# Layer two's relation messages of a four-layer graph network: masked operands and one accumulated bank in place of masked products

### What is the reference?

```python
def _L2_gnn_ref(x, W_rel, W_self_w, W_self_b, edge_index, edge_type):
    N, E, D_IN, D_OUT, R = (50000, 12500, 128, 128, 8)
    n = x.shape[0]
    out = x @ W_self_w.T + W_self_b
    src = edge_index[0]
    dst = edge_index[1]
    h = jnp.einsum('nd,rdo->rno', x, W_rel)
    msg = h[edge_type, src]
    agg = jax.ops.segment_sum(msg, dst, num_segments=n)
    deg = jax.ops.segment_sum(jnp.ones_like(dst, dtype=x.dtype), dst, num_segments=n)
    deg = jnp.maximum(deg, 1.0)[:, None]
    out = jax.nn.relu(out + agg / deg)
    return out
...
x = _layernorm(x + _L2_gnn_ref(x, ..., edge_index, edge_type_8), axis=-1)
```

### Which lines change?

The edge types of a group are loaded as a row, broadcast to all 128 partitions. VectorE makes eight copies `xm[r]` of the transposed states, in which the columns of edges of another type are zero. TensorE multiplies each of the four tiles of each copy with its relation's matrix, 32 products, adding the eight relations of a tile in PSUM, so that one bank holds the messages of all four tiles. VectorE copies that bank to `msg`. The pieces move in the step's list: four masks behind the first node unit, four masks, all products, the preparation of the next group and the copy behind the second. GpSimd's split waits for that copy, and the load of a later group's edge types for the masks.

```diff
@@ in setup and program: pat8 and m.relation (the row 0..7) go @@
@@ layers: the order of a step @@
-        rels = [("rel", j, h) for j in range(T) for h in range(2)]
-            2: {1: [("turn", ("msg", 0))], 2: rels[0:2], 3: rels[2:4], 4: rels[4:6], 5: rels[6:8]},
+            2: {1: [("turn", ("msg", 0))], 2: [("mask", 0)], 3: [("mask", 1), ("relmm",), ("prepare",), ("rel",)]},
...
-            if phase > 1 and u == ends[1]:
+            if phase > 2 and u == ends[1]:
                 order += [("prepare",)]
...
-            kinds = [sb(f"kinds{i}", [P, T], I32) for i in range(2)]
-            kindf, kmask = sb("kindf", [P, T]), sb("kmask", [P, T, R])
-            prod = [sb(f"prod{i}", [P, R, D]) for i in range(2)]
+            kinds = [sb(f"kinds{i}", [128, B], I32) for i in range(2)]
+            xm = [sb(f"xm{r}", [128, B]) for r in range(R)]
@@ loads @@
+                    if phase == 2:
+                        until(mask_done, R * (g - 1))
...
-                    sp.dma_start(kinds[par][:, :], kind_v[bass.ds(g, 1), :, :].rearrange("g p t -> (g p) t")).then_inc(ids_in[par], 16)
+                    sp.dma_start(kinds[par][:, :], a["edge_type_8"][bass.ds(B * g, B)].partition_broadcast(128)
+                                 ).then_inc(ids_in[par], 16)
@@ GpSimd's split @@
-                    pool.wait_ge(msg_done, g + 1)
+                    if phase == 2:
+                        pool.wait_ge(mm_read, read(("rel",), g))
+                    else:
+                        pool.wait_ge(msg_done, g + 1)
@@ TensorE @@
-                    elif kind == "rel":
-                        j, h = arg
-                        pe.wait_ge(t_copied, read(("msg", 0), g))
-                        bank = product(g, ("rel", j, h))
-                        nc.tensor.matmul(bank[0:P, :], xT[("msg", 0)][:, j * P:(j + 1) * P],
-                                         m.wrel[:, 4 * h:4 * h + 4, :].rearrange("p r n -> p (r n)"),
-                                         start=True, stop=True).then_inc(mm_done, 1)
+                    elif kind == "relmm":
+                        bank = product(g, ("rel",))
+                        for j in range(T):
+                            for r in range(R):
+                                if j == 0:
+                                    pe.wait_ge(mask_done, R * g + r + 1)
+                                last = nc.tensor.matmul(bank[0:P, j * D:(j + 1) * D], xm[r][:, j * P:(j + 1) * P],
+                                                        m.wrel[:, r, :], start=(r == 0), stop=(r == R - 1))
+                        last.then_inc(mm_done, 1)
@@ VectorE, in "same": the cast of kinds and the making of kmask go @@
@@ VectorE @@
+                    elif kind == "mask":
+                        if arg[0] == 0:
+                            dve.wait_ge(t_copied, read(("msg", 0), g))
+                            if not (isinstance(g, int) and g == 0):
+                                dve.wait_ge(mm_done, count(prods, ("rel",), g - 1))
+                        for r in range(4 * arg[0], 4 * arg[0] + 4):
+                            nc.vector.scalar_tensor_tensor(xm[r][:, :].rearrange("q (t p) -> q t p", t=T),
+                                                           kinds[par][:, :].rearrange("q (p t) -> q t p", t=T), float(r),
+                                                           xT[("msg", 0)][:, :].rearrange("q (t p) -> q t p", t=T),
+                                                           ALU.is_equal, ALU.mult).then_inc(mask_done, 1)
                     elif kind == "rel":
-                        j, h = arg
-                        item = ("rel", j, h)
-                        bank = bank_of(item)[0:P, :].rearrange("p (r n) -> p r n", r=4)
-                        dve.wait_ge(mm_done, count(prods, item, g))
...
-                        nc.vector.tensor_tensor(prod[j % 2][:, 4 * h:4 * h + 4, :], bank,
-                                                kmask[:, j, 4 * h:4 * h + 4].unsqueeze(2).to_broadcast([P, 4, D]),
-                                                ALU.mult).then_inc(mm_read, 1)
-                        if h == 1:
...
-                            ins = nc.vector.tensor_reduce(msg[:, j, 0:D], prod[j % 2][:, :, :].rearrange("p r n -> p n r"),
-                                                          mybir.AxisListType.X, ALU.add)
-                            ins.then_inc(msg_done if j == T - 1 else msg_part, 1)
+                        dve.wait_ge(mm_done, count(prods, ("rel",), g))
+                        dve.wait_ge(dd.sum_mm, g)
+                        nc.vector.tensor_copy(msg[:, :, 0:D], bank_of(("rel",))[0:P, :].rearrange("p (t n) -> p t n", t=T)
+                                              ).then_inc(mm_read, 1)
```

More of the change, by code:

```diff
@@ L135, in setup @@
         pat = sb("pat", [P, T], I32)
-        pat8 = sb("pat8", [P, R], I32)
         loaded, raw_in, rows_in = sem("loaded"), sem("raw_in"), sem("rows_in")
@@ L177, in _ @@
             nc.gpsimd.iota(pat[:, :], pattern=[[P, T]], base=N, channel_multiplier=1).then_inc(made, 1)
-            nc.gpsimd.iota(pat8[:, :], pattern=[[1, R]], base=0, channel_multiplier=0).then_inc(made, 1)
-            pool.wait_ge(made, 7)
+            pool.wait_ge(made, 6)
             nc.gpsimd.affine_select(out=m.ident[:, :], in_=m.ident[:, :], compare_op=ALU.not_equal, fill=1.0,
@@ L196, in _ @@
             link(nc.vector.memset(m.eps[:, :], EPS))
-            dve.wait_ge(made, 10)
+            dve.wait_ge(made, 9)
             link(nc.vector.tensor_copy(m.sink[:, :], pat[:, :]))
-            link(nc.vector.tensor_copy(m.relation[:, :], pat8[:, :]))
             link(nc.vector.memset(m.corr[:, :], 0.0))
@@ L214, in _ @@
             pe.wait_ge(raw_in, 48)
-            pe.wait_ge(made, 10)
+            pe.wait_ge(made, 9)
             for i in range(3):
@@ L1024, in layers @@
         msg_done, msg_part = sem("msg_done"), sem("msg_part")
+        mask_done = sem("mask_done") if phase == 2 else None
         logit_mm, gate_arg, gate_exp = sem("logit_mm"), sem("gate_arg"), sem("gate_exp")
@@ L1029, in layers @@
         banks = Banks(m, K, mm_read)
-        src_v, dst_v, kind_v = (a[k].rearrange("(g p t) -> g p t", t=T, p=P) for k in ("src", "dst", "edge_type_8"))
+        src_v, dst_v = (a[k].rearrange("(g p t) -> g p t", t=T, p=P) for k in ("src", "dst"))
         xq = a["x"].rearrange("(g p q r) n -> q g p (r n)", p=P, q=Q, r=T)
@@ L1377, in copy @@
                 if not (isinstance(g, int) and g == 0):
-                    user = job[1] if job[0] != "msg" else ("z",) if phase == 3 else prods[-1]
-                    act.wait_ge(mm_done, count(prods, user, g - 1))
+                    if phase == 2 and job[0] == "msg":
+                        act.wait_ge(mask_done, R * g)
+                    else:
+                        act.wait_ge(mm_done, count(prods, ("z",) if job[0] == "msg" else job[1], g - 1))
                 nc.scalar.copy(xT[job][:, :], m.pt[(par * J + k) % 2][:, 0:B]).then_inc(t_copied, 1)
@@ L1534, in step @@
                     if kind == "same":
[L1535 to L1542, removed]
                         dve.wait_ge(ids_in[par], nth(IDS, g, par))
@@ L1568, in step @@
                         prepare(g + 1, 1 - par)
-                    elif kind == "rel":
-                        j, h = arg
-                        item = ("rel", j, h)
-                        bank = bank_of(item)[0:P, :].rearrange("p (r n) -> p r n", r=4)
-                        dve.wait_ge(mm_done, count(prods, item, g))
[L1574 to L1578, removed]
-                        nc.vector.tensor_tensor(prod[j % 2][:, 4 * h:4 * h + 4, :], bank,
-                                                kmask[:, j, 4 * h:4 * h + 4].unsqueeze(2).to_broadcast([P, 4, D]),
-                                                ALU.mult).then_inc(mm_read, 1)
-                        if h == 1:
-                            dve.wait_ge(mm_read, read(item, g))
-                            if j == 0:
-                                dve.wait_ge(dd.sum_mm, g)
-                            ins = nc.vector.tensor_reduce(msg[:, j, 0:D], prod[j % 2][:, :, :].rearrange("p r n -> p n r"),
-                                                          mybir.AxisListType.X, ALU.add)
-                            ins.then_inc(msg_done if j == T - 1 else msg_part, 1)
@@ L1719, in program @@
         m.corr = sb("corr", [128, 2])
-        m.relation = sb("relation", [P, R])
         m.hb = [sb(f"hb{i}", [128, B]) for i in range(2)]
```

### What did one profiled run look like?

How to read it: one execution, slowest core, us unless ns; L and a number is a source line. 1 busy time by engine, 2 the same in 40 slices (tenths; PEclk the granted TensorE clock), 3 DMA queues, 4 the chain that set the end, 5 groups by cost and what they waited for, 6 DMA issues and landing times. The chain is left out here.

```text
span 4353.2 us, 69307 instructions
## 1 busy us (share of the span) xinstructions
PE 2576.1 (59%) x17108; PEld 2040.2 (47%) x17108; DVE 2594.7 (60%) x9368; ACT 2002.2 (46%) x5105; POOL 2519.0 (58%) x1839
## 2 busy tenths in 40 slices
PE   2687885666566667646777777746666564222221
PEld 1455553444466666645556555535555554212121
DVE  2466563333377777758888888846666664343432
ACT  1344443333378888864444445535555553122221
POOL 1788886666323333345555555446666663678786
PEclk8899887888789899988988989977777776556555
DMA  8776664554366666654545444434444441222221
GB/s 289 178 162 160 162 160 105 153 151 146 99 170 163 164 153 163 162 118 104 116 109 116 106 112 109 96 70 101 93 93 95 90 99 31 61 66 62 66 62 45
DMA packets 483395, 518.12 MB, mean 119 GB/s; under 512 B 283057, under 2 KB 393414, under 8 KB 468141
## 3 DMA queue, kind: packets, MB, share of 16 engines
q1 hardware_dynamic: 220866, 410.45, 32.7%
q0 software_dynamic: 262400, 106.37, 15.5%
HBM read 253.89 MB, written 261.26 MB: 118 GB/s over the span
## 5 line engine op out<-in xcount | busy, mean ns | idle before, releaser
L1204 POOL DMA_INDIRECT l_ga<-table,l_ids x600 | 732.2, 1220 | 294.6 <-issue 249.4
L1388 ACT ACTIVATE all_xb<-all_xb,l_bias,l_rstd 125x128 f32<-125x128 f32 x1600 | 658.8, 482 | 357.8 <-DVE l_bias L1529 357.3
L1218 POOL DMA_INDIRECT table<-l_sums,l_rows x200 | 401.1, 2006 | 569.9 <-issue 374.9
L1388 ACT ACTIVATE l_xo<-l_xo,l_bias,l_rstd 125x128 f32<-125x128 f32 x800 | 329.4, 482 | 529.7 <-DVE l_bias L1529 529.5
L1322 PE MATMUL pm<-all_row,all_ones 128*125 128x512 bf16 x600 | 276.7, 461 | 310.7 <-ACT l_xT L1380 231.2
L1218 POOL DMA_INDIRECT table<-l_sums,l_lidx x100 | 199.6, 1996 | 319.5 <-issue 263.2
L1380 ACT COPY l_xT<-pt 128x500 f32<-128x500 f32 x575 | 321.0, 577 | 100.9 <-PE pt L1299 91.8
L1555 DVE BATCH_NORM_STATS2 l_st<-all_xb 125x6 f32<-125x128 f32 x1600 | 347.7, 280 | 0.0
L1402 ACT ACTIVATE l_logv<-l_mv,all_eps 125x4 f32<-125x4 f32 x600 | 171.0, 285 | 383.7 <-DVE l_mv L1560 382.8
L1299 PE MATMUL pt<-all_ident,l_emb 125*128 125x125 f32 x200 | 48.1, 421 | 455.6 <-DVE l_emb L1482 455.6
L1560 DVE BATCH_NORM_AGGREGATE l_mv<-l_st 125x2 f32<-125x6 f32 x2400 | 228.9, 157 | 116.7 <-DVE l_st L1555 73.6
(11 more groups left out here) (229 smaller groups left out, 7077.7 us busy)
## 6 DMA issues: line engine op xcount, KB each, us to landing
table<-all_zero SPq DMA_DIRECT2D x100, 1031.2 KB, 7.1
l_xs<-state SPq DMA_DIRECT2D x100, 448.0 KB
state<-l_xo SPq DMA_DIRECT2D x75, 448.0 KB
hidden<-p_dhid SPq DMA_DIRECT2D x100, 250.0 KB
all_hb<-hidden SPq DMA_DIRECT2D x100, 250.0 KB
p_dx<-in_x SPq DMA_DIRECT2D x25, 896.0 KB
all_xb<-in_x SPq DMA_DIRECT2D x100, 224.0 KB
out<-all_xb SPq DMA_DIRECT2D x100, 224.0 KB
```

Source lines behind the costliest of these rows:

```text
L1204: pool.indirect_dma_start(out=ga[par][:, k, :], out_offset=None, in_=m.table[phase - 1][:, :], in_offset=index(ids[par][:, k:k + 1].bitcas ...
L1218: pool.indirect_dma_start(out=m.table[phase][:, :], out_offset=index(at), in_=sums[par][:, j, :], in_offset=None, compute_op=ALU.add).then ...
L1388: last = nc.scalar.activation(o[:, j, :], o[:, j, :], ACT.Identity, bias=bias[:, n, j:j + 1], scale=rstd[:, n, j:j + 1])
```

### How fast was the old version?

| what | value |
|---|---|
| median of three runs | 4361.53 us |
| profiled execution, its time | 4354.89 us |
| profiled execution, its span | 4353.2 us |
| mean granted TensorE clock | 0.813 |
| VectorE busy | 2594.7 us (60%) |
| TensorE matmuls busy | 2576.1 us (59%) |
| GpSimd busy | 2519.0 us (58%) |
| ScalarE busy | 2002.2 us (46%) |

### Faster or slower?

Slower: a run takes 1.2% more time than it did.

The kernel became slower: 4414.68 us median (4408.29 to 4419.51, four runs) against 4361.58 us, a ratio of 1.0123 with a 95% interval of 1.0107 to 1.0139. The forecast was 4282 us, with 4235 to 4330 as its range.

A forecast was written before the change was run, and what follows sets the result against it. VectorE was taken to bound layer two's 25 steps: 7.9 us less work, about 4 us new wait and 0.7 us for the clock make 32.0 us a step, saving 80 us, 4361.5 to about 4282 us. Range 4235 to 4330.

The forecast's parts named there:

- the engine in front: In layer two's steps of 35.2 us, VectorE fills most of a step and TensorE waits for its masked products.
- VectorE loses 7.9 us of work a step: Layer two's steps: products, reductions and small mask of 13.4 us go; masks of 4.8 us and a 0.7 us copy come.
- about 4 us of new wait for the products: Before VectorE's bank copy: 64 TensorE instructions, 8.3 us at full clock, come after the eighth mask, only partly hidden.
- 0.7 us for a lower TensorE clock: Added per step because idle TensorE may run part of the products at 1.92 us for eight instructions, not 1.04.
- the key comparison: Price row for VectorE's masks: four comparisons with the same strided integer operand take 2.41 us, so eight masks 4.8 us.
- 6.6 us before it binds: GpSimd's loop idles 13.94 us before the scatter here, 7.34 us in layer three; some 6.6 us a step can go.
- The way in which the prediction let the kernel end slower: All products at the lower clock, 15.4 us; 13 us wait for 7.9 saved, 5 us more a step, 4487 us; chance 0.08.

### Why was the prediction wrong?

The prediction took VectorE for the engine in front. It said that VectorE loses 7.9 us of work a step, that about 4 us of new wait for the products and 0.7 us for a lower TensorE clock come back, and that a step therefore falls from 35.2 to 32.0 us. Measured: 2.4 us less work, 4.6 us more idle time, and a step of 37.4 us. The wait had about its forecast size; the step of the prediction that failed is the saving of work.

**The price of a mask was too low, and this was enough to turn the sign.** The prediction priced the eight masks at 4.8 us by the key comparison, which reads an integer row with the same step of four words at 0.60 us. The eight masks took 7.8 us. When the masks read the types contiguously, and nothing else changed (each edge is then masked by the type of another edge, so this kernel prices the read and does not compute the layer), four took 2.42 us instead of 3.87, the forecast price, and the kernel took 4323.9 us: 38 us faster than before instead of 53 us slower, and inside the forecast range of 4235 to 4330. So the main cause of the miss is the strided read of the edge types in the masks, 3.0 us a step. Why the same step costs a mask 0.37 us while the comparison took 0.60 us in all is not shown: the comparison has one tensor operand and writes bf16, a mask has two and writes f32, and no run separates these. The Trainium skill (SBUF — State Buffer, section "Door 1: The DMA port swizzle") says that consecutive accesses to one 16-byte line run at full bandwidth and that each crossing to a new line pays. The step here is 16 bytes, and the masks agree, at 0.97 against 0.60 us; whether the comparison pays too, no run shows.

**Other work on VectorE grew as well.** Of the missing 5.5 us of saving (7.9 less 2.4), 3.0 are the masks. Four groups grew beside them: scaling the gathered rows from 1.66 to 2.13 us a step (33.2 / 20 and 40.4 / 19), the small bias instruction from 1.25 to 1.76 us (24.4 / 19.5 and 32.5 / 18.5), the key comparisons from 2.42 to 2.74 us (48.4 / 20 and 49.4 / 18) and the cast of the keys from 0.17 to 0.52 us (3.4 / 20 and 9.4 / 18). The last three grew only where they met GpSimd's split of the messages, as the last section shows. The rest is spread over small groups and was not separated.

**The wait was sized about right, in part by luck.** VectorE idled 4.6 us more a step, against 4 + 0.7. The new wait, for the 50 TensorE instructions behind the last mask, is 5.5 us; other waits became 0.9 us shorter, which the prediction did not have. These instructions ran at the lower clock for their first 3.4 us at least, a cost that the prediction had at 0.7 us. They took 7.93 us. With contiguous masks, each feeding four products at once, and the types loaded apart, 32 took 3.74 us at a granted clock of 1.00:

```profile
2411.21 3.74 PE L1356 MATMUL pm<-all_wrel,l_xm 128*125 128x128 f32 x32
```

An estimate of the lower clock's cost is therefore 2.1 us (7.93 - 50 x 3.74 / 32).

**A second loop was seen as a floor and not as something that the change lengthens.** The prediction allowed GpSimd's loop (gather, split, sum, scatter) 6.6 us before it binds. The edge types had been in one group of loads with the indices that the gather needs before, too, but the change made this whole group wait for the last mask, and in a step of its trace the gather idled 5.75 us. When each mask fed four products at once the kernel took 4366.4 us, with the edge types loaded apart from those indices 4381.4 us, and with both 4285.4 us: 48 and 33 us gained alone, 129 us together. So two loops of nearly equal length, VectorE's with its wait for TensorE and GpSimd's with its wait for the masks, held a step, and releasing both turns the sign too, with the masks still at 1.05 us. The granted clock rose from 0.84 to 0.92 as well; its part in that gain was not separated.

**What was right, and what only looks so.** Products and reductions did leave VectorE (12.9 us a step), and TensorE's columns stayed equal. With both these waits released and the masks still at 1.05 us a step is 31.9 us, near the forecast 32.0, but by other terms: 2.4 us less work and 0.9 us less idle time than before (27.7 and 4.2 us a step), and not 7.9 us less work and 4.7 us more waiting. The way in which the prediction let the kernel end slower, everything at the lower clock and waited for, came in part; with contiguous masks it would not have been enough, as the 4323.9 us show.

### What carries over to other kernels?

Price an instruction by a row that is alike in its tensor operands, its types and its step, and not only in its length: here a row with the same step cost 0.60 us in a comparison with one tensor operand and 0.97 us in a mask with two. When a buffer's reload is given a new condition, follow who else waits for that reload: a wait placed ahead of four loads that share a semaphore holds back all of them. And let accumulated products follow their operands' order of arrival. With each mask feeding four products at once, and nothing else changed, all 64 instructions of a step ran on TensorE while VectorE worked, at a granted clock of 1.00, and the 5.5 us of wait before VectorE's copy were gone (stretch, length, then busy time and instructions of PE, PEld, DVE, ACT and POOL, clock, DMA share, GB/s):

```profile
2417.30:2424.50 7.20, 7.20 (x68) 7.20 (x68) 6.99 (x21) 2.04 (x6) 6.59 (x3) 1.00 0.24 19
```

### What did the runs show of the hardware?

A VectorE instruction of four elements per partition stretches when GpSimd subtracts in SBUF (its split of the messages). In the changed kernel:

```profile
2432.24 1.15 DVE L1535 SCALAR_TENSOR_TENSOR l_bias<-l_mv,l_rstd 125x4 f32<-125x4 f32 x1
2432.27 1.08 POOL L299 TENSOR_TENSOR l_rest<-l_msg 125x528 f32<-125x528 f32 x1
```

The same instruction takes 0.15 us elsewhere, and here it ends 0.04 us after GpSimd's. The Trainium skill (SBUF — State Buffer, section "Who interferes with whom") says that a VectorE instruction with two SBUF inputs contends with a GpSimd instruction that reads SBUF, and the trace agrees, at 1.0 us in this meeting.

Between 2100 and 2800 us the bias instructions that overlapped the split took 8.0 us before (8 of 117) and 16.7 us in the changed kernel (11 of 111); all others took about 0.15 us each in both. The cast of the keys, with one input, took 0.17 us in 11 cases and 0.68 to 1.49 us in the 7 that overlapped the split, each ending 0.03 to 0.05 us after a GpSimd instruction. Four key comparisons took 2.42 us apart from the split and 3.27 us where they began together with half of it, which none did before.

Scaling took 0.21 us an instruction before, where none of it ran beside GpSimd's gathers or scatters (2100 to 2700 us), and 0.27 us in the changed kernel, where all of it did.

GpSimd's scatters took 2.18 us in the median in the changed kernel, against 1.99 before. Between 2100 and 2700 us, the 15 that ran beside masks alone took 2.17 to 2.63 us, and the 16 that ran beside the scaling of the gathered rows and no mask took 1.97 to 2.03 us. With masks that read contiguously, 31 scatters beside masks and no scaling took 2.02 to 2.09 us. So the longer scatters go with the strided masks; by what mechanism, no run shows.
